# The last rounding step of a quantised GELU moves from VectorE to ScalarE, and a ring buffer goes from three slots to four

## What was changed

The ring buffers ft and fki get a fourth slot, and the guard of the first ScalarE step (E1) names the tile four before instead of three. fu5 keeps its three slots. The last step, E8 (subtract the rounding constant, scale by 1/256, write gbuf), is now a ScalarE activation behind E7, with drains ahead of both, and the waits on gbuf go to ScalarE's semaphore. To make room, x1rd (the input of the layer norm) goes from two slots to one, and its load waits for the layer-norm step that read it last.

```diff
+            v.memset(nmc256[:], -49152.0)
...
-        x1rd = esB.enter_context(nc.sbuf_tensor("x1rd", [128, 2, 1024], F32))
+        x1rd = esB.enter_context(nc.sbuf_tensor("x1rd", [128, 1024], F32))
...
-        ft = esB.enter_context(nc.sbuf_tensor("ft", [128, 3, 512], F32))
-        fki = esB.enter_context(nc.sbuf_tensor("fki", [128, 3, 512], F32))
+        ft = esB.enter_context(nc.sbuf_tensor("ft", [128, 4, 512], F32))
+        fki = esB.enter_context(nc.sbuf_tensor("fki", [128, 4, 512], F32))
...
-                   g=ln2_ap.get((bi - 1, tt + 2) if tt < 2 else (bi, tt - 2)), first=first,
+                   g=ln2_ap_last[0], first=first,
...
-            def ev(sc, hm=hm, hb=hb, i=i, w=w1_pe, vg=e6_hist.get(h - 3)):
+            def ev(sc, hm=hm, hb=hb, i4=i4, w=w1_pe, vg=e6_hist.get(h - 4)):
                 sc.wait_ge(c_pe.sem, w)
                 if vg is not None:
                     sc.wait_ge(c_v.sem, vg)
                 sc.drain()
-                sc.activation(ft[:, i, :], pA[:, hb * 512:(hb + 1) * 512], AF.Identity,
+                sc.activation(ft[:, i4, :], pA[:, hb * 512:(hb + 1) * 512], AF.Identity,
...
-            def ev(sc, i=i, j=j, w=e1_hist[(h, "vb")], fg=e8_hist.get(h - 2)):
+            def ev(sc, i=i, j=j, w=e1_hist[(h, "vb")], fg=e6_hist.get(h - 2)):
...
-            def ev(sc, i=i, j=j, w=e6_hist[h]):
+            def ev(sc, bi=bi, hm=hm, i=i, j=j, w=e6_hist[h],
+                   gg=w2_last_of.get(bi - 2)):
                 sc.wait_ge(c_v.sem, w)
-                sc.add(fji[:, j, :], fu5[:, i, :], cmc[:, 0:1]).then_inc(c_s.sem, 1)
+                if gg is not None:
+                    sc.wait_ge(c_pe.sem, gg)
+                sc.drain()
+                sc.add(fji[:, j, :], fu5[:, i, :], cmc[:, 0:1])
+                sc.drain()
+                sc.activation(gbuf[:, bi % 2, hm, :], fji[:, j, :], AF.Identity,
+                              bias=nmc256[:, 0:1],
+                              scale=1.0 / 256.0).then_inc(c_s.sem, 1)
             p.on("scalar", ev)
             c_s.n += 1
-            t3q_done = c_s.n
-
-            def ev(v, bi=bi, hm=hm, j=j, w=t3q_done, gg=w2_last_of.get(bi - 2)):
-                v.wait_ge(c_s.sem, w)
-                if gg is not None:
-                    v.wait_ge(c_pe.sem, gg)
-                v.tensor_scalar(gbuf[:, bi % 2, hm, :], fji[:, j, :], -MC,
-                                1.0 / 256.0, ALU.add, ALU.mult).then_inc(c_v.sem, 1)
-            p.on("vector", ev)
-            c_v.n += 1
-            e8_hist[h] = c_v.n
+            e8_hist[h] = c_s.n
...
-                t.wait_ge(c_v.sem, gd)
+                t.wait_ge(c_s.sem, gd)
```

More of the change, by code:

```diff
@@ L75, in build @@
         phf = es.enter_context(nc.sbuf_tensor("phf", [128, 1], F32))
+        nmc256 = es.enter_context(nc.sbuf_tensor("nmc256", [128, 1], F32))
         bqt = es.enter_context(nc.sbuf_tensor("bqt", [128, 16], F32))
@@ L690, in build @@
         ln2_tr = {}
+        ln2_ap_last = [None]
         def ln2_L(bi, tt):
@@ L695, in ln2_L, with ev @@
             first = (bi == 0 and tt == 0)
-            def ev(sy, s=s, tb=tb, tt=tt, par=par, stv=x1_store_vals[(s, tb, tt)],
-                   g=ln2_ap.get((bi - 1, tt + 2) if tt < 2 else (bi, tt - 2)), first=first,
+            def ev(sy, s=s, tb=tb, tt=tt, stv=x1_store_vals[(s, tb, tt)],
+                   g=ln2_ap_last[0], first=first,
                    a=last_pe_A, b=last_v_A, c=last_s_A):
@@ L706, in ev @@
                     sy.wait_ge(c_s.sem, g)
-                sy.dma_start(out=x1rd[:, par, :],
+                sy.dma_start(out=x1rd[:, :],
                              in_=x1s[s, tb * TB + tt * 128:tb * TB + (tt + 1) * 128, :]
@@ L718, in ev @@
                 v.wait_ge(s_x[par].sem, w)
-                v.bn_stats(ln2d[:, par, 0:6], x1rd[:, par, 0:512])
-                v.bn_stats(ln2d[:, par, 6:12], x1rd[:, par, 512:1024])
+                v.bn_stats(ln2d[:, par, 0:6], x1rd[:, 0:512])
+                v.bn_stats(ln2d[:, par, 6:12], x1rd[:, 512:1024])
                 v.drain()
@@ L757, in ev @@
                 sc.drain()
-                sc.activation(xn2tm[:], x1rd[:, par, :], AF.Identity,
+                sc.activation(xn2tm[:], x1rd[:, :], AF.Identity,
                               bias=ln2d[:, par, 17:18],
@@ L763, in ln2_B @@
             ln2_ap[(bi, tt)] = c_s.n
+            ln2_ap_last[0] = c_s.n
         def ln2_C1(bi, tt):
@@ L798, in act_E012 @@
             i = h % 3
+            i4 = h % 4
             grp = hm // 2
@@ L831, in act_E012, with ev @@
             sid_done = c_s.n
-            def ev(v, i=i, w=sid_done, sg=e5_hist.get(h - 3)):
+            def ev(v, i=i, i4=i4, w=sid_done, sg=e5_hist.get(h - 3)):
                 v.wait_ge(c_s.sem, w)
@@ L836, in ev @@
                     v.wait_ge(c_s.sem, sg)
-                v.tensor_scalar(fki[:, i, :], ft[:, i, :], -1152.5, 1152.5,
+                v.tensor_scalar(fki[:, i4, :], ft[:, i4, :], -1152.5, 1152.5,
                                 ALU.max, ALU.min)
                 v.drain()
-                v.tensor_scalar(ft[:, i, :], fki[:, i, :], MC, -MC,
+                v.tensor_scalar(ft[:, i4, :], fki[:, i4, :], MC, -MC,
                                 ALU.add, ALU.add).then_inc(c_v.sem, 1)
@@ L847, in act_E34, with ev @@
             i = h % 3
-            def ev(sc, i=i, w=e1_hist[(h, "va")]):
+            i4 = h % 4
+            def ev(sc, i=i, i4=i4, w=e1_hist[(h, "va")]):
                 sc.wait_ge(c_v.sem, w)
                 sc.drain()
-                sc.activation(fu5[:, i, :], ft[:, i, :], AF.Identity,
+                sc.activation(fu5[:, i, :], ft[:, i4, :], AF.Identity,
                               bias=p155[:, 0:1], scale=1.0 / 64.0).then_inc(c_s.sem, 1)
@@ L856, in act_E34, with ev @@
             u5_done = c_s.n
-            def ev(v, i=i, w=u5_done):
+            def ev(v, i=i, i4=i4, w=u5_done):
                 v.wait_ge(c_s.sem, w)
-                v.tensor_scalar(fki[:, i, :], fu5[:, i, :], MC, -MC, ALU.add, ALU.add)
+                v.tensor_scalar(fki[:, i4, :], fu5[:, i, :], MC, -MC, ALU.add, ALU.add)
                 v.drain()
-                v.scalar_tensor_tensor(ft[:, i, :], fki[:, i, :], -1.0, fu5[:, i, :],
+                v.scalar_tensor_tensor(ft[:, i4, :], fki[:, i4, :], -1.0, fu5[:, i, :],
                                        ALU.mult, ALU.add)
                 v.drain()
-                v.tensor_scalar(fu5[:, i, :], ft[:, i, :], 0.5, None,
+                v.tensor_scalar(fu5[:, i, :], ft[:, i4, :], 0.5, None,
                                 ALU.add).then_inc(c_v.sem, 1)
@@ L879, in ev @@
                 sc.drain()
-                sc.activation(fgl[:, j, :], fki[:, i, :], AF.Gelu, bias=neg4[:, 0:1],
+                sc.activation(fgl[:, j, :], fki[:, i4, :], AF.Gelu, bias=neg4[:, 0:1],
                               scale=0.25)
-                sc.activation(fji[:, j, :], fki[:, i, :], AF.Gelu, bias=neg375[:, 0:1],
+                sc.activation(fji[:, j, :], fki[:, i4, :], AF.Gelu, bias=neg375[:, 0:1],
                               scale=0.25).then_inc(c_s.sem, 1)
@@ L887, in act_E56, with ev @@
             s3_done = c_s.n
-            def ev(v, i=i, j=j, w=s3_done):
+            def ev(v, i=i, i4=i4, j=j, w=s3_done):
                 v.wait_ge(c_s.sem, w)
-                v.tensor_sub(ft[:, i, :], fji[:, j, :], fgl[:, j, :])
+                v.tensor_sub(ft[:, i4, :], fji[:, j, :], fgl[:, j, :])
                 v.drain()
-                v.scalar_tensor_tensor(fki[:, i, :], ft[:, i, :], 256.0, fu5[:, i, :],
+                v.scalar_tensor_tensor(fki[:, i4, :], ft[:, i4, :], 256.0, fu5[:, i, :],
                                        ALU.mult, ALU.mult)
                 v.drain()
-                v.scalar_tensor_tensor(fu5[:, i, :], fgl[:, j, :], 256.0, fki[:, i, :],
+                v.scalar_tensor_tensor(fu5[:, i, :], fgl[:, j, :], 256.0, fki[:, i4, :],
                                        ALU.mult, ALU.add).then_inc(c_v.sem, 1)
@@ L1040, in build @@
                 if (g - 3) % NHM == NHM - 1:
-                    g_done_of[(g - 3) // NHM] = c_v.n
+                    g_done_of[(g - 3) // NHM] = c_s.n
         for j in range(8):
```

## What the kernel has to compute

```python
def float2fix(x, mantissa_bits):
    s = jnp.float32(2.0 ** mantissa_bits)
    q = jnp.round(x * s) / s
...
def pwlin_gelu_basic(x, mantissa_bits_in, mantissa_bits_out):
    xq = float2fix(x, mantissa_bits_in)
    y = jnp.interp(xq, _PWL_X, _PWL_Y)      # 33 points of GELU on [-4, 4]
    y = jnp.where(xq > 4.0, xq, jnp.where(xq < -4.0, jnp.float32(0.0), y))
    return float2fix(y, mantissa_bits_out)
...
x = x + attention(layernorm(x))
h = layernorm(x) @ w1 + b1
h = float2fix(h, 8); h = pwlin_gelu_basic(h, 8, 8); h = float2fix(h, 8)
x = x + float2fix(h @ w2 + b2, 8)
```

## The kernel as it stood

| | before |
|---|---|
| median time | 4398.35 us (4391.64 to 4565.35, 3 runs) |
| profiled execution, its own time | 4393.07 us |
| its span on the slowest core | 4391.5 us |
| busy share of the span: PE / DVE / ACT / POOL | 62% / 52% / 50% / 15% |
| 3000 to 3300 us, 300 us: DVE / ACT / PE busy | 217.78 / 155.39 / 188.03 us |
| granted TensorE clock in that stretch | 0.75 |
| idle before L826 (ScalarE writes ft), 256 times | 726.8 us, 582.2 of it for DVE L896 |

### Profiler output for the unedited kernel

The page is one execution under the profiler, slowest core; times in us unless marked ns, Lnnn a source line. Parts: engine busy times, 40 slices in busy tenths (PEclk is TensorE's granted clock), DMA queues, the critical chain, the costliest instruction groups (busy, mean ns, idle before and its releaser), DMA issues.

```text
span 4391.5 us, 42218 instructions; the slowest of 8 cores (4377.1 to 4391.5 us)
## 1 busy us (share of the span) xinstructions
PE 2738.6 (62%) x10880; PEld 951.5 (22%) x10880; DVE 2271.6 (52%) x3594; ACT 2216.1 (50%) x2622; POOL 666.6 (15%) x1234
## 2 busy tenths in 40 slices
PE   0597676757617975757674345665566665656576
PEld 0241111111103411111111112222222222222232
DVE  2113444443430243434344476776768676777784
ACT  1227474747413284748473355545555454545552
POOL 1010000000000000000001223232223232322330
PEclk9999898989858998989897567777677777777787
DMA  5120101000222101010102733343334343433341
GB/s 103 39 29 3 30 14 32 13 32 13 41 77 39 20 4 40 4 41 4 41 4 65 114 48 46 68 60 65 56 69 67 51 75 49 68 62 63 51 72 46
DMA packets 202279, 199.19 MB, mean 45 GB/s; under 512 B 23488, under 2 KB 166848, under 8 KB 202048
## 3 DMA queue, kind: packets, MB, share of 16 engines
q0 software_dynamic: 169792, 95.82, 17.3%
q1 hardware_dynamic: 32256, 100.68, 7.1%
HBM read 249.13 MB, written 33.55 MB: 64 GB/s over the span
## 4 chain that ended last, share of the span: by engine, by line
PE 27%; DVE 23%; ACT 18%; DVEq 12%; issue 10%; DMA 7%; ACTq 3%; POOL 1%; SPq 0%; POOLq 0%
ACT PTb L507 11%; PE pAT L521 5%; PE pA L321 5%; DMA xstream<-x 5%; DVEq L892 5%; PE pA L494 4%; DVE fki L893 4%; DVE fu L896 4%; DVE ft L862 4%; PE pBT L523 3%; PE pA L949 3%; ACT ft L826 3%; DVEq L861 3%; PE pA L355 3%; ACTq L851 2%
## 5 line engine op out<-in xcount | busy, mean ns | idle before, releaser
L507 ACT ACTIVATE PTb<-pA,negB 128x1024 bf16<-128x1024 f32 x1024 | 1096.8, 1111 | 556.2 <-PE pA L497 552.0
L811 PE MATMUL pA<-xn,w1s 128*128 128x512 bf16 x2048 | 692.9, 502 | 639.1 <-ACT ft L826 597.9
L678 POOL DMA_DIRECT2D w1s<-w x1024 | 555.9, 579 | 1313.3 <-PE pA L811 1286.5
L521 PE MATMUL pAT<-PTb,vtm 128*65 128x512 bf16 x1024 | 413.7, 404 | 286.5 <-ACT PTb L507 193.0
L949 PE MATMUL pA<-w2b,gbuf 128*128 128x512 bf16 x2048 | 495.0, 404 | 118.8 <-DVE gbuf L918 118.8
L826 ACT ACTIVATE ft<-pA,b 128x512 f32<-128x512 f32 x256 | 175.9, 687 | 726.8 <-DVE fu L896 582.2
L811 PEld LDWEIGHTS pA<-xn,w1s 128*128 128x128 bf16 x2048 | 229.3, 118 | 1067.5 <-issue 958.3
L494 PE MATMUL pA<-qfm,kfm 64*128 64x512 bf16 x1024 | 407.1, 408 | 65.4 <-DVEq L593 63.0
L523 PE MATMUL pBT<-PTb,vtm 128*65 128x512 bf16 x1024 | 412.0, 402 | 0.0
L497 PE MATMUL pA<-qfm,kfm 64*128 64x512 bf16 x1024 | 407.3, 408 | 0.0
L386 DVE COPY uAB<-pAT 65x512 f32<-65x512 f32 x64 | 44.0, 687 | 619.2 <-PE pBT L523 603.5
(11 more groups left out here) (82 smaller groups left out, 3432.3 us busy)
## 6 DMA issues: line engine op xcount, KB each, us to landing
w1s<-w POOLq DMA_DIRECT2D x1024, 64.0 KB, 2.6
xstream<-x SPq DMA_DIRECT2D x64, 512.0 KB, 4.1
x1rd<-x1s SPq DMA_DIRECT2D x64, 512.0 KB, 5.2
x1s<-x1t SPq DMA_DIRECT2D x32, 512.0 KB, 2.9
out<-outt SPq DMA_DIRECT2D x64, 256.0 KB, 2.3
wstr<-wqkv POOLq DMA_DIRECT2D x96, 128.0 KB, 6.0
w2b<-w POOLq DMA_DIRECT2D x32, 256.0 KB, 29.0
attn<-stgB POOLq DMA_DIRECT2D x64, 64.0 KB, 1.9
```

The source lines that it names most:

```text
L507: sc.activation(PT[:, kt % 2, :], pA[:, off:off + 1024], AF.Exp, bias=negB[:, 0:1], scale=SCALE).then_inc(c_s.sem, 1)
L521: t.matmul(pAT[0:65, :], lhs[:, 2 * pr, :], PT[:, kt % 2, 0:512], start=(kt == 0), stop=(kt == NKT - 1), skip_group_check=True)
L678: gp.dma_start(out=w1s[:, sl, dc, :], in_=w1[dc * 128:(dc + 1) * 128, grp * 256:(grp + 1) * 256]).then_inc(c_lw[sl].sem, 16)
L811: ins = t.matmul(pA[:, hb * 512:(hb + 1) * 512], w1s[:, sl, dc, (hm % 2) * 128:(hm % 2 + 1) * 128], xn2[:, bi % 2, dc, :], start=(dc == 0) ...
```

## A guess before measuring

VectorE and ScalarE, handing each feed-forward tile back and forth, were taken to set the pace. The terms 107 + 129 + 21 - 25 gave 232 us less, 4166 us; predicted 4165 us, range 4110 to 4260.

## Measured

Change in run time: -6.2%.

| | before | after |
|---|---|---|
| median of all runs | 4498.77 us (10 runs, lowest 4391.64) | 4144.15 us (8 runs, lowest 4137.24) |
| span of the profiled execution | 4391.5 us | 4138.5 us |
| first L837/L843 to the end of the span | 1921.9 us | 1677.3 us |
| granted TensorE clock, 3000 to 3300 us | 0.75 | 0.81 |

The kernel is faster: the ratio is 0.938, 95% interval 0.9314 to 0.9445. Many executions of both kernels had some cores at a lower clock, so the plain medians mislead, and the ratios, the profiled spans and what is read from them are of executions without such cores. Those of the kernel after took 4137.24 to 4144.18 us; that is inside the predicted range of 4110 to 4260 us and 21 to 28 us under the predicted 4165 us.

A forecast was written before the change was run, and what follows sets the result against it.

The forecast's parts named there:

- the moved step: Feed-forward tiles: taking L918 off VectorE saves 0.42 us in each of 256 tiles, 107 us.
- the short waits for ft: Feed-forward: a fourth ft lets ScalarE write one tile ahead, removing 0.66 us waits in 102 of 134 tiles, 129 us.
- seven block starts: Second matmul's wait for the last gbuf: it now comes from ScalarE, 3 us less, seven times, 21 us.
- gave 25 us back: Feed-forward tiles: 0.1 us a tile, 25 us, deducted from the gain because the engines would be nearly level.
- ScalarE's round: Feed-forward: grows from 3.52 us by one more pass (0.71) and drains to about 4.4 us, just under VectorE's 4.59.
- The risk named: ScalarE becomes the limit: a 5.7 us round cancels every gain, about 4420 us with table loads; slower was given 0.03.

## Looking back

### Why the prediction was right

**Main cause.** In the feed-forward half VectorE and ScalarE alternate on each tile, and the three-slot buffer ft tied them together: ScalarE could not write the next ft until VectorE had finished the tile three before, and VectorE then stood still until the new ft came. That wait was 212 us in all before and 70 us after. The step that was moved (L918 before, the last one of a tile) is not part of this loop. With ft and fki at four slots alone the feed-forward half was 141 us shorter (1921.9 to 1780.7 us). With the last step moved to ScalarE alone it was 26 us shorter. Both together gave 244.6 us, because in plain rounds the moved step lay inside the wait: without the fourth slot VectorE's wait for ft merely grew from 0.66 to 1.00 us a round and the round stayed at 5.7 us; the 126 plain rounds were 716.7 us before and 716.5 us with the step moved alone. With the fourth slot there, moving the step took another 43 us off them.

**The sum.** The prediction took 107 us for the moved step, 129 us for the short waits for ft, 21 us for seven block starts, and gave 25 us back. By the rows it was 103 us for the step, 121 us for the short waits (127.4 to 6.5 us) and 21 us for the block starts (85.0 to 63.6 us). So the terms held as an account of the two changes made together. They are not what each part is worth: the step alone gave 26 us, not 107. Read as separate gains they would have misled anyone who made only one of them. The prediction did say that ScalarE could not write ft before VectorE had ended L896 (its step just before the moved one) of the tile three before. The same sentence, followed once round the loop, shows that L918 isn't on it at all: from the start of ft to VectorE's first step 0.86 us, VectorE's steps to the end of L896 4.67 us, 0.14 us to the next ft, 5.67 us together. The prediction didn't take that step. That its 107 us came out right is in part luck: it gave no reason why they should come off, and they do only because the fourth slot was added at the same time.

**ScalarE's round.** It was put at about 4.4 us, just under VectorE's 4.59. It is 4.60 us, and VectorE's is 4.58: the added pass starts 0.79 us after the one before it, behind its drain, and that one 0.79 us after its own forerunner, where it was 0.61 us before the change without a drain. This was mis-sized, and the margin of 0.2 us that the forecast saw isn't there. It cost little because the two rounds only just meet; a ScalarE round longer by a few tenths would have cut into the gain, and the prediction had nothing that excluded it. That they are level was shown from both sides: one VectorE pass more (0.50 us) made the feed-forward half 112 us longer, and one pass less made it 60 us shorter where 108 us would have come off if VectorE alone had set the pace, while ScalarE went on at 4.58 us from ft to ft in plain rounds. Plain rounds still gave 40 us, because after each longer VectorE round ScalarE had tiles ready on which VectorE could catch up.

**The block start.** Three us less were forecast, because ScalarE can finish the last gbuf while VectorE is still busy. VectorE's pause went from 11.85 to 8.94 us in the block start read above, and from 85.0 to 63.6 us over all seven, 3.1 us each. The reason given is only half of it: with the step moved alone the seven pauses were 81.0 us, and with the fourth slot alone 88.7 us. It takes both. In one block start of each kernel the second matmul began 0.25 us after VectorE's last work before, 0.8 us ahead of its end with the step moved alone, and 2.3 us ahead of it with both. That ScalarE can be further ahead only where the guard lets it is the likely reason.

**What was given back.** The prediction set aside 25 us, 0.1 us a tile, for waits in both directions. They hardly came: of 256 rounds VectorE waited for ft in 31, 6.5 us in all without the block starts and the very first, and these are already taken off above. The distance between the forecast 232 us and the 253 us by which the span fell is these 25 us, less 12 us by which the other terms fell short, plus 8 us from ahead of the first tile (2469.6 to 2461.2 us), where the wait for the first weights differed; those 8 us are not shown to be owed to the change.

**The side that did not come.** The risk named was a ScalarE round of 5.7 us, from drains and waits in both directions. It is 4.60 us; ScalarE waits for VectorE's results 42 times before its fifth pass, 26 us in all. The one slot of x1rd was free as well: alone, in the kernel before, it left the feed-forward half at 1920.9 us against 1921.9.

**TensorE.** Its clock went from 0.75 to 0.81 of full speed in the same 300 us, but it was not what gave the time. In both kernels TensorE stands still for ft, as its waits over the feed-forward half show, before and after:

```profile
PE pA L811 <- ACT ft L826: 597.9, 165, 10.6
```

```profile
PE pA L817 <- ACT ft L832: 458.9, 151, 8.9
```

It stood still less (busy 188.03 us of the 300 before, 198.09 after), and the granted clock was higher. The clock by itself doesn't explain the time: with one VectorE pass more on top of the kernel after, the clock in the same stretch was 0.81 as well, and the feed-forward half was 112 us longer. At the block start read above the second matmul took 0.32 us less.

**Busy share.** In "Perfetto Trace Analysis", section "Identifying the Most-Contended Engine", the Trainium skill says to find the engine of highest occupancy and to optimise it first. In the feed-forward stretch that is VectorE (217.78 of 300 us), and taking a step off it, by itself, gave 26 us for 107 us of removed work (256 x 0.42). The same page, under "Optimization Strategy", says that a gap that repeats on the engine that should be saturated can mean there isn't enough room for the next tile. This case's trace agrees: the wait for ft came 199 times, and one more slot took all but 9 of them away.

### What to carry to other kernels

When two engines hand tiles back and forth, follow the loop that a buffer's reuse guard closes and add up its times; a step that isn't on the loop is worth next to nothing until the loop is cut (26 us here, none of it in plain rounds), and then it is worth its time (103 us here). Cut it first with one more slot (here 0.7 us a round), and take the room from a buffer whose load has rounds to spare. Then compare the two engines' rounds start to start, drains included: once they are level (4.60 and 4.58 us here) one engine's saving is no longer the kernel's: a pass of 0.42 us less on VectorE gave 60 of 108 us. That moving a further step from one to the other would gain nothing is what this suggests; no run tried it.

### What the runs showed of the hardware

- A ScalarE pass over 128x512 is 0.69 to 0.73 us long. The next one starts 0.63 us after it with no drain between (L888 to L890, 3010.56 to 3011.19) and 0.77 to 0.81 us after it behind a drain (L832 to L859 0.77, L890 to L921 and L921 to L923 0.79, L859 to L888 and L923 to L832 0.81). Six passes, five of them with a drain ahead, make 4.60 us. The prediction had reckoned with 4.4.
- On VectorE the same shows: 0.50 us from L872 to the repeated pass behind a drain, for a pass of 0.43 us, and 0.34 us from L926 to the independent L981 with none.
- A load of ScalarE's function table costs little more than its own 1.28 us. In the kernel before, L880 starts 2.08 us after L852 where a load lies between them (3305.54 to 3307.62, the load at 3306.33) and 0.80 us after it where none does (3410.26 to 3411.06).
